# Latent attention: transposes and products issued in twos

## The edit

TensorE's list alone changes. In units in which `starts(v)` does not hold (all but three of them) the four steps of a half go in twos: two `turn`s, then two `weigh`s, then whatever projections stood behind either of the two. The lists of the other engines, the banks, the semaphores and the operations stay as they were.

```diff
-                    for i in range(4 * d, 4 * d + 4):
-                        if 1 <= v <= UNITS:
-                            turn(v - 1, i)
-                        w, at = (v - 2, i + 4) if d == 0 else (v - 1, i - 4)
-                        if 0 <= w < UNITS:
-                            weigh(w, at)
-                        if i != 4 and out_at(v, i):
-                            project_out((v - 4) // 2, (0, 0, 1, 1, 2, 2, 3, 3)[i])
-                        if starts(v) and 1 <= i <= PRE:
-                            turn_pre(v // UB + 1, i - 1)
-                        if i in (5, 6) and ahead(v):
-                            project((v + 1) // 2, i - 4)
+                    step = 1 if starts(v) else 2
+                    for i0 in range(4 * d, 4 * d + 4, step):
+                        for i in range(i0, i0 + step):
+                            if 1 <= v <= UNITS:
+                                turn(v - 1, i)
+                        for i in range(i0, i0 + step):
+                            w, at = (v - 2, i + 4) if d == 0 else (v - 1, i - 4)
+                            if 0 <= w < UNITS:
+                                weigh(w, at)
+                        for i in range(i0, i0 + step):
+                            if i != 4 and out_at(v, i):
+                                project_out((v - 4) // 2, (0, 0, 1, 1, 2, 2, 3, 3)[i])
+                            if starts(v) and 1 <= i <= PRE:
+                                turn_pre(v // UB + 1, i - 1)
+                            if i in (5, 6) and ahead(v):
+                                project((v + 1) // 2, i - 4)
```

## What the kernel has to compute

```python
q_r = einsum('bshq,hqr->bhsr', q_big, W_qr)
k_r = einsum('bld,hdr->bhlr', kv_rope, W_kr)
scores = einsum('bhsr,bhlr->bhsl', q_r, k_r)
attn = softmax(scores, axis=-1)
ctx_c = einsum('bhsl,bld->bhsd', attn, kv_rope)
ctx_lat = einsum('bhsd,hkd->bshk', ctx_c, w_kc_kv)
out = ctx_lat.reshape(b, s, H * K) @ Wo.T
```

## Baseline

| | |
|---|---|
| median of 3 runs | 3087.33 us (3087.09 to 3088.63) |
| the profiled execution, its own time | 3083.38 us |
| its span in the profile | 3081.5 us |
| TensorE matmul (PE) busy over the span | 2645.3 us (86%) |
| VectorE (DVE) | 2018.2 us (65%) |
| ScalarE (ACT) | 1593.1 us (52%) |
| GpSimd (POOL) | 1520.3 us (49%) |
| scaling by the reciprocal sum, L377 POOL, x256 | 726.4 us, mean 2849 ns |
| remainder of a transposed step, L627 DVE, x512 | 348.7 us, mean 686 ns |
| transposes, L460 PE, x2048 | 313.4 us, mean 276 ns |
| copy of a transposed step, L541 ACT, x512 | 296.3 us, mean 588 ns |

### One profiled run, no edit

The page is one execution under the profiler, slowest core; times in us unless marked ns, Lnnn a source line. Parts: engine busy times, 40 slices in busy tenths (PEclk is TensorE's granted clock), DMA queues, the critical chain, the costliest instruction groups (busy, mean ns, idle before and its releaser), DMA issues. The chain is left out here.

```text
span 3081.5 us, 47970 instructions
## 1 busy us (share of the span) xinstructions
PE 2645.3 (86%) x16464; PEld 2227.2 (72%) x16464; DVE 2018.2 (65%) x3879; ACT 1593.1 (52%) x3448; POOL 1520.3 (49%) x1172
## 2 busy tenths in 40 slices
PE   6599999999999999966999178887875699999993
PEld 4388888878887888866999156666755588888882
DVE  2467766766677666635554456566655889989966
ACT  1366665656565666512342056555542277777740
POOL 0477767776777776603220411121110667777736
PEclk8799999999999999966999679999995799999997
DMA  9311111111111111014341500000002299999957
GB/s 375 116 42 45 56 46 62 63 46 45 56 56 45 45 54 37 28 69 143 135 139 65 163 5 4 1 4 1 1 37 84 99 316 345 346 334 344 340 187 215
DMA packets 107665, 354.06 MB, mean 115 GB/s; under 512 B 12464, under 2 KB 18224, under 8 KB 95536
## 3 DMA queue, kind: packets, MB, share of 16 engines
q1 hardware_dynamic: 75984, 221.62, 20.0%
q0 software_dynamic: 31456, 129.52, 12.5%
HBM read 286.61 MB, written 64.49 MB: 114 GB/s over the span
## 5 line engine op out<-in xcount | busy, mean ns | idle before, releaser
L377 POOL TENSOR_SCALAR la_prob<-la_prob,la_rsum 128x1024 f32<-128x1024 f32 x256 | 726.4, 2849 | 327.4 <-DVE la_rsum L637 327.1
L627 DVE TENSOR_TENSOR la_pt_l<-la_ps_t,la_pt_h 128x512 fp32r<-128x512 f32 x512 | 348.7, 686 | 129.4 <-ACT la_pt_h L541 125.3
L541 ACT CAST la_pt_h<-la_ps_t 128x512 fp32r<-128x512 f32 x512 | 296.3, 588 | 219.5 <-PE la_ps_t L460 219.5
L632 DVE TENSOR_REDUCE la_nmax<-la_ps_s 128x1 f32<-128x1024 f32 x256 | 306.6, 1219 | 99.2 <-PE la_ps_s L448 98.9
L548 ACT ACTIVATE la_prob<-la_ps_s,la_nmax 128x1024 f32<-128x1024 f32 x256 | 287.0, 1121 | 155.1 <-DVE la_nmax L632 146.8
L1629 DVE TENSOR_TENSOR ex_w_l<-moe_raw,ex_w_h 128x512 fp32r<-128x512 f32 x375 | 323.8, 918 | 50.7 <-ACT ex_w_h L1580 50.3
L460 PE MATMUL la_ps_t<-all_ident,la_prob 128*128 128x128 f32 x2048 | 313.4, 276 | 23.9 <-DVE la_pt_l L627 20.8
L476 PE MATMUL la_ps_o<-la_pt_h,la_kv_h 128*128 128x256 f32 x1024 | 329.5, 322 | 1.1 <-DVE la_pt_l L627 0.8
L460 PEld LDWEIGHTS la_ps_t<-all_ident,la_prob 128*128 128x128 f32 x2048 | 238.8, 141 | 88.5 <-issue 41.0
L477 PE MATMUL la_ps_o<-la_pt_l,la_kv_h 128*128 128x256 f32 x1024 | 288.6, 282 | 0.0
L478 PE MATMUL la_ps_o<-la_pt_h,la_kv_l 128*128 128x256 f32 x1024 | 288.1, 281 | 0.0
(11 more groups left out here) (333 smaller groups left out, 7172.7 us busy)
## 6 DMA issues: line engine op xcount, KB each, us to landing
y<-ex_y SPq DMA_DIRECT2D x146, 256.0 KB, 7.5
moe_raw<-in_wgu SPq DMA_DIRECT2D x33, 1024.0 KB, 6.0
la_mo<-out_weights SPq DMA_DIRECT2D x32, 1024.0 KB, 4.8
la_rec<-pair_weights SPq DMA_DIRECT2D x32, 640.0 KB, 3.9
moe_raw<-in_wd SPq DMA_DIRECT2D x33, 512.0 KB, 8.7
ex_wgu<-in_wgu SPq DMA_DIRECT2D x8, 1408.0 KB, 7.0
out_weights<-fold_mo SPq DMA_DIRECT2D x16, 512.0 KB, 4.5
xn<-rt_xn SPq DMA_DIRECT2D x32, 256.0 KB, 2.2
```

The costliest lines, as they stand in the source:

```text
L377: pool.tensor_scalar(prob[:, v % 2, a, d, :], prob[:, v % 2, a, d, :], rsum[:, n % 8:n % 8 + 1], None, ALU.mult).then_inc(normed, 1)
L541: act.copy(pt_h[:, n % RING, :], ps_t[m % 2][:]).then_inc(turn_high, 1)
L627: dve.tensor_tensor(pt_l[:, n % RING, :], ps_t[m % 2][:], pt_h[:, n % RING, :].bitcast(F32), ALU.subtract).then_inc(turn_low, 1)
L632: dve.tensor_reduce(nmax[:, n % 8:n % 8 + 1], ps_s[a][:], AX.X, ALU.max, negate=True).then_inc(maxed, 1)
```

## Measured

Change in run time: +4.0%.

The changed kernel took 3209.91 us (median of 4 runs, 3204.43 to 3214.84), the kernel before 3087.98 us (4 runs, 3087.09 to 3088.68): a ratio of 1.0395 with a 95% interval of 1.0372 to 1.0417, so about 122 us slower. The profiled execution took 3214.84 us, its span is 3213.0 us.

What follows compares the result with a forecast made beforehand. The prediction took TensorE to bound the changed stage; added waits of 3.4 us per two units, about 100 us in 32 pairs, were cut to 85 us for overlap, giving 3172 us, range 3095 to 3220 us.

Steps and rivals of the forecast that it cites:

- TensorE bounds the stage: In the stage that changes, TensorE is busy 247 of 255 us at full granted clock; VectorE and ScalarE have about a third free.
- TensorE's work does not get shorter: Four transposes and six products make the same 1.16 us as the 1.14 us step spacing, leaving no switching cost to save.
- The second transpose of a group comes earlier, its remainder does not: Second transpose comes 0.7 us earlier, often 1.4 us more; its remainder does not, as the copy stands behind an exponential.
- the sum: All waits together: 3.4 us per two units, about 100 us in 32 pairs, forecast as 85 us more for some overlap.
- the second half of an even unit: Step 7 waits for the remainder of step 5, which ends at 607.61; TensorE stands still for 1.0 us.
- the first half of an odd one: By the same order of copy and remainder, a wait estimated at 0.7 us in this half.
- the first half of an even one: About 1 us of wait; the remainder also waits behind an addition whose projection now comes later.
- the key projection moved to the end: In an odd unit, the next scores need the last key projection after copy, subtraction and hand-overs: some 0.7 us uncovered.
- The other side: Earlier transposes feed ScalarE and VectorE sooner, removing half of TensorE's 3% idling: about 3070 us; chance of faster 0.13.

## Afterwards

### Why the prediction was right, and which term it had too small

The main cause: TensorE bounds the latent attention, and the change lets it run into a bank that is not yet empty. With two banks, the second transpose of a group needs the remainder of the second transpose of the group before, and that remainder, or the copy that it is made from, stands behind an exponential, a maximum or an addition in the lists of ScalarE and VectorE, which the change left as they were. TensorE's waits for a remainder rose from 9.9 to 55.1 us in the same 700 us. When only those lists were put into the same twos, TensorE's list as changed, the kernel took 3093.8 us instead of 3209.9, ratio 1.0018 to the kernel before: 116 of the 122 us are back, and these waits were down to 3.3 us.

- TensorE bounds the stage. Right: its busy time fell from 247 to 228 of 255 us at the same granted clock, 1.00, and the kernel lost 121.5 us between the first and the last score product.
- TensorE's work does not get shorter. Right: eight transposes and twelve products in twos take 2.31 us, two alternating steps 2.30. With the twos in the first two steps of each half alone, where banks are free, the time was that of before (ratio 1.0000, 0.9987 to 1.0012).
- The second transpose of a group comes earlier, its remainder does not. Right: with the twos in the last two steps of each half alone the kernel lost 102 us. With the transposes in twos and the projections left in place the loss was 75 us, with late projections and alternating transposes 45 us, of which 0.68 us per two units is the key projection and a part is again the bank (23.4 us of waits).
- The step that fell short was the sum. The prediction counted 1.0 us in the second half of an even unit, 0.7 in the first half of an odd one, about 1 in the first half of an even one and 0.7 for the key projection moved to the end: 3.4 us per two units. In 32 pairs that is 109 us, which it put as about 100; it then took 15 us off, since some of the waits would overlap. The medians show no such overlap: 1.16, 0.91 and 2.02 us (the last holds the key projection's 0.68) less 0.17 in the second half of an odd unit make 3.92 us. The scores that begin a half wait for little else than the late key projection (8.7 us of 700), so the losses of the halves add up: 3.92 us in some 31 pairs are the 121.5 us of the stage. 85 us was forecast and 122 measured, inside the range given; of the 37 us between them some 24 are the rounding and the discount, some 13 the terms that were too small.
- The largest single term was the first half of an even unit, 1.3 us beside the key projection, where about 1 was counted. The prediction named two causes there, the copy behind an exponential and the addition of an output projection, which stands ahead of the remainder and now comes behind two products. In the unit shown here it is the addition that ends the wait. All engines of the changed kernel, first half of an even unit:

```profile
650.70 0.58 ACT L545 CAST la_pt_h<-la_ps_t 128x512 fp32r<-128x512 f32 x1
...
651.99 0.60 PE L460 MATMUL la_ps_t<-all_ident,la_prob 128*128 128x128 f32 x4
652.19 0.69 DVE L657 TENSOR_TENSOR all_x<-la_ps_p,all_x 128x512 f32<-128x512 f32 x1 [0.82 <-PE la_ps_p L493]
...
652.80 0.68 DVE L631 TENSOR_TENSOR la_pt_l<-la_ps_t,la_pt_h 128x512 fp32r<-128x512 f32 x1
653.39 0.15 DVE L641 RECIPROCAL la_rsum<-la_ssum 128x1 f32<-128x1 f32 x1
...
653.62 0.63 PE L460 MATMUL la_ps_t<-all_ident,la_prob 128*128 128x128 f32 x4 [1.04 <-DVE la_pt_l L631]
```

The copy is done at 651.28. VectorE idles 0.82 us until the projection is done, adds it, and only then, at 652.80, makes the remainder that TensorE waits for: each engine waits for the other, by the order of two lists. With the twos in the last two steps of each half alone, where that projection comes one product earlier, this half took 10.43 us instead of 11.14. In the first half of an odd unit, 20 us earlier, the copy behind an exponential (done at 632.12) and a maximum ahead of the remainder (done at 632.13) end together.

- The other side was that transposes issued earlier feed the other engines sooner, with about 3070 us. It did not come: only the second half of an odd unit got shorter, by 0.17 us.

The Trainium skill, "Perfetto Trace Analysis", section "Optimization Strategy", says that the same gap repeating on the engine that should be saturated "can mean there isn't enough SBUF/PSUM for the next tile to be allocated". The trace agrees as to what is waited for: 57 waits for a bank, 55.1 us in 700. As to the remedy, the run with the reordered lists brought these waits to 3.3 us with the same two banks.

What stays open: the 6 us that were not regained (interval 3 to 9) are put down to the late key projection, less what the odd unit gained, by the waits of the trace alone; no run had the reordered lists and the projections in their old place at once. Nor did a run have the reordered lists with TensorE's old list, so what they gain by themselves is not shown; TensorE idled 7.7 of 255 us in the kernel before, which over the 1166 us of the stage gives 35 us as an estimate of the most, well below the 116. That a third bank would do the same as the reordering was not tried.

### What to carry to other kernels

Where two engines hand buffers round, the order of the producer's list and that of the consumers' lists are one schedule: regrouping one alone makes each item wait for whatever stands ahead of its release in the other. Before regrouping, ask for each item when its buffer is freed, and by which instruction of the other list, not how long the copy takes. Grouping equal operations on TensorE was worth nothing by itself here (2.31 against 2.30 us), where the starts already followed each other at the sum of the single operations' pace.

### What the hardware showed besides

The repeated gaps did not cost clock: in the changed kernel TensorE stood still for about 1 us at a time, three times in two units (1.07, 1.04 and 0.95 us between 627 and 668 us), and the granted clock of 455 to 710 us stayed at 1.00, the 2.4 GHz level:

```profile
455.00:710.00 255.00, 229.36 (x1569) 187.91 (x1567) 158.66 (x257) 139.77 (x273) 165.95 (x82) 1.00 0.14 47
```
